# Gated edge MLP with a segment sum: TensorE's loop of two chunks, two edge buffers, bias presets on VectorE and ScalarE, edge distances on GpSimd

## The diff under test

TensorE no longer makes any bias; the helper operands for that and their set-up on GpSimd are gone. VectorE now presets both halves for chunks with s = 0, 1, 2, and for s = 3 the second half alone, and ScalarE writes the first half there, behind hidden. GpSimd works out the distances of the edges from the window's start, all but the first four chunks, in int32 instead of fp32. Without bias matmuls TensorE's steps differ only in the parity of the chunk, so its loop has two steps instead of four, and the edges use two buffers (two more for the first two chunks): a load starts once the first layer of two chunks earlier is done, where it was four.

```diff
 def load_x(j, s):
-    sp.dma_start(x_in[s][:, :], x_edges[:, bass.ds(j * SLOTS + s, 1), :]...).then_inc(x_loaded[s], 16)
+    slot = TURN + s if isinstance(j, int) and j == 0 and s < TURN else s % TURN
+    sp.dma_start(x_in[slot][:, :], x_edges[:, bass.ds(j * BODY + s, 1), :]...).then_inc(x_loaded[slot], 16)
...
 with sp.Fori(3, CHUNKS // BODY - 1) as j:
     for s in range(BODY):
-        sp.wait_ge(first_done, j * SLOTS + (s + 1 - SLOTS))
+        sp.wait_ge(first_done, j * BODY + (s + 1 - TURN))
         load_x(j, s)
-    sp.wait_ge(x_added, j)
-    load_nodes(j)
-    sp.wait_ge(rel_ready, j)
-    load_dst_t(j)
+        if s == 1:
+            sp.wait_ge(rel_ready, j - 1)
+            load_dst_t(j)
+            sp.wait_ge(x_added, j)
+            load_nodes(j)
...
 # GpSimd, behind its adds of a chunk
+if s == 1 and not (isinstance(b, int) and b == BLOCKS - 1):
+    relative(b + 1)
...
 # ScalarE, at the end of a step, behind hidden
+if s == 3 and exists(c + 2):
+    act.wait_ge(silu_ready, c + 1)
+    act.activation(p_second[s % 2][:, 0, :, :], bias_two[:, 0, :].rearrange("p (k d) -> p k d", k=1)
+                   .broadcast_to([P, 2 * TILES, D]), ACT.Copy).then_inc(odd_biased, 1)
...
 # VectorE
-presets = (s + 2) % BODY < PRESETS and exists(c + 2)
-if presets:
+presets = exists(c + 2)
+if presets and s != 3:
     dve.wait_ge(silu_ready, c + 1)
-    preset(s, 0, biased)
+    preset(s, 0, odd_biased if s % 2 else biased)
 gated(c, s)
 if presets:
     preset(s, 1, biased)
-if s == 3 and exists(c + 1):
-    dve.wait_ge(dst_t_in, j * 16 + 32)
-    relative(j + 1)
...
 # TensorE
 pe.sem_inc(second_begun, 1)
-for o in range(2 if s % BODY >= PRESETS else 0):
-    rows = slice(D * o, D * o + D)
-    for m in range(2):
-        pe.matmul(p_second[s % 2][D * m:D * m + D, o, :, :], bias_ones[rows, :],
-                  bias_rows[rows, :].rearrange("p (o n) -> p o n", o=1).broadcast_to([D, 2 * TILES, D]),
-                  start=True, stop=False, skip_group_check=True)
...
-with pe.Fori(0, CHUNKS // BODY - 1) as j:
-    for s in range(BODY):
-        c = j * BODY + s
+with pe.Fori(0, (CHUNKS - BODY) // TURN) as j:
+    for s in range(TURN):
+        c = j * TURN + s
         sums_of(c, s)
-        if (s + 2) % BODY < PRESETS:
-            pe.wait_ge(biased, presets(j, s + 2))
+        set_bias(j + 1, s)
         pe.wait_ge(gate_ready, c + 1)
-        second(s + 2, second_done)
+        second(s, second_done)
         pe.wait_ge(sums_staged, c + 1)
         pe.wait_ge(x_loaded[s], j * 16 + 32)
-        first(s + 4, first_done)
+        first(s, s, first_done)
```

More of the change, by code:

```diff
@@ L15 @@
 BODY = 4
-PRESETS = 3
 CHUNKS = -(-EDGES // (CHUNK * BODY)) * BODY
@@ L23 @@
 LEAD = 2
-SLOTS = 4
+TURN = 2
+SLOTS = 2 * TURN
 ZEROS = SUM_COLS // 3, SUM_COLS * 2 // 3
@@ L73, in build @@
         b1g1 = sb("b1g1", [P, 1])
-        bias_in = sb("bias_in", [P, D])
         bias_two = sb("bias_two", [P, 2, D])
[L76 to L79, removed]
         warm_rows = sb("warm_rows", [P, P], bf16)
@@ L94, in build @@
         dst_first = sb("dst_first", [P, CHUNKS], i32)
-        base = sb("base", [P, CHUNKS])
+        base = sb("base", [P, CHUNKS], i32)
         dst_starts = sb("dst_starts", [1, 2, CHUNKS], i32)
@@ L102, in build @@
         most_outside = sb("most_outside", [1, 1], i32)
-        rel = sb("rel", [P, CHUNKS, 2 * TILES])
+        rel = sb("rel", [P, CHUNKS, 2 * TILES], i32)
         target = sb("target", [P, 1, 2 * TILES])
@@ L125, in build @@
         iota_ready, consts = sem("iota_ready"), sem("consts")
-        warm_rows_ready, bias_ones_ready, bias_step = sem("warm_rows_ready"), sem("bias_ones_ready"), sem("bias_step")
+        warm_rows_ready = sem("warm_rows_ready")
         first_begun, second_begun, seg_begun = sem("first_begun"), sem("second_begun"), sem("seg_begun")
         sums_zero, sums_third_zero = sem("sums_zero"), sem("sums_third_zero")
-        rel_ready, rel_ended = sem("rel_ready"), sem("rel_ended")
+        first_rel_ready, rel_ready, rel_ended = sem("first_rel_ready"), sem("rel_ready"), sem("rel_ended")
         outside_step, outside_counted = sem("outside_step"), sem("outside_counted")
@@ L134, in build @@
         onehot_ready, msg_ready = sem("onehot_ready"), sem("msg_ready")
-        biased, bias_two_in, bias_in_ready, second_warm = (sem("biased"), sem("bias_two_in"), sem("bias_in_ready"),
-                                                           sem("second_warm"))
+        biased, odd_biased = sem("biased"), sem("odd_biased")
+        bias_two_in, second_warm = sem("bias_two_in"), sem("second_warm")
         w_biased = sem("sweep_biased")
@@ L208, in load_x @@
             def load_x(j, s):
-                sp.dma_start(x_in[s][:, :], x_edges[:, bass.ds(j * SLOTS + s, 1), :].rearrange("p a n -> p (a n)"))\
-                  .then_inc(x_loaded[s], 16)
+                slot = TURN + s if isinstance(j, int) and j == 0 and s < TURN else s % TURN
+                sp.dma_start(x_in[slot][:, :], x_edges[:, bass.ds(j * BODY + s, 1), :].rearrange("p a n -> p (a n)"))\
+                  .then_inc(x_loaded[slot], 16)
             def load_dst_t(j):
@@ L231, in _ @@
             for j in range(1, 3):
-                for s in range(SLOTS):
-                    sp.wait_ge(first_done, (j - 1) * SLOTS + s + 1)
+                for s in range(BODY):
+                    sp.wait_ge(first_done, j * BODY + s + 1 - TURN)
                     load_x(j, s)
-                sp.wait_ge(x_added, j)
-                load_nodes(j)
-                sp.wait_ge(rel_ready, j)
-                load_dst_t(j)
-            with sp.Fori(3, CHUNKS // SLOTS - 1) as j:
-                for s in range(SLOTS):
-                    sp.wait_ge(first_done, j * SLOTS + (s + 1 - SLOTS))
-                    load_x(j, s)
[L243 to L253, removed]
+                    if s == 1:
+                        sp.wait_ge(first_rel_ready, 1)
+                        wait(sp, rel_ready, j - 1)
+                        load_dst_t(j)
+                        sp.wait_ge(x_added, j)
+                        load_nodes(j)
+            with sp.Fori(3, CHUNKS // BODY - 1) as j:
+                for s in range(BODY):
+                    sp.wait_ge(first_done, j * BODY + (s + 1 - TURN))
+                    load_x(j, s)
+                    if s == 1:
+                        sp.wait_ge(rel_ready, j - 1)
+                        load_dst_t(j)
+                        sp.wait_ge(x_added, j)
+                        load_nodes(j)
+            for s in range(BODY):
+                sp.wait_ge(first_done, CHUNKS - BODY + s + 1 - TURN)
+                load_x(CHUNKS // BODY - 1, s)
+                if s == 1:
+                    sp.wait_ge(rel_ready, CHUNKS // BODY - 2)
+                    load_dst_t(CHUNKS // BODY - 1)
+                    sp.wait_ge(x_added, BLOCKS - 1)
+                    load_nodes(BLOCKS - 1)
             def chunk_work(c):
@@ L276, in _ @@
             pool.memset(warm_rows[:, :], 1.0).then_inc(warm_rows_ready, 1)
[L278 to L282, removed]
             pool.memset(fours[:, :], 4.0).then_inc(fours_ready, 1)
@@ L287, in _ @@
             pool.memset(sums[:, ZEROS[0]:ZEROS[1]], 0.0).then_inc(sums_zero, 1)
[L288 to L307, removed]
             pool.wait_ge(starts_in, 16)
@@ L327, in add_nodes, with relative @@
                 pool.tensor_tensor(sums[0:D, cols], sums[0:D, cols], x_t[:, :], ALU.add).then_inc(x_added, 1)
+            def relative(j):
+                chunks = bass.ds(j * BODY, BODY)
+                pool.wait_ge(dst_t_in, j * 16 + 16)
+                pool.tensor_tensor(rel[:, chunks, :], dst_t[:, chunks, :],
+                                   base[:, chunks].rearrange("p (c o) -> p c o", o=1).broadcast_to([P, BODY, 2 * TILES]),
+                                   ALU.subtract).then_inc(rel_ready, 1)
             def add(b, s):
@@ L343, in add @@
                                        staged[s % BODY][:, h, :], ALU.add).then_inc(sums_added, 1)
+                if s == 1 and not (isinstance(b, int) and b == BLOCKS - 1):
+                    if isinstance(b, int) and b == 0:
+                        pool.wait_ge(base_ready, 2)
+                    relative(b + 1)
                 if isinstance(b, int) and b == 0:
@@ L408, in step @@
                     first(s + 2, hidden_ready)
+                if s == 3 and exists(c + 2):
+                    if isinstance(j, int) and j == 0:
+                        act.wait_ge(bias_two_in, 16)
+                    act.wait_ge(silu_ready, c + 1)
+                    act.activation(p_second[s % 2][:, 0, :, :], bias_two[:, 0, :].rearrange("p (k d) -> p k d", k=1)
+                                   .broadcast_to([P, 2 * TILES, D]), ACT.Copy).then_inc(odd_biased, 1)
             pipeline(act, step)
@@ L471, in step @@
                         for o in range(2):
-                            preset(k, o, biased)
```

(61 more changed lines are left out.)

## What the kernel has to compute

```python
# x: (12500, 64) nodes; edge_attr_64: (400000, 64); dst is sorted
def mlp(e):
    h = silu(e @ W1 + b1);  h = silu(h @ W2 + b2)
    g = silu(e @ G1 + g1);  g = sigmoid(g @ G2 + g2)
    return h * g
summed = segment_sum(mlp(edge_attr_64), dst, 12500)
y = 2 * x + summed
out = (y - mean(y)) / sqrt(var(y) + 1e-5)      # over the 64 features
```

## Where the time went without the edit

| what | value |
|---|---|
| time, median of 3 (lowest to highest) | 943.79 us (942.43 to 944.37) |
| the profiled execution: time, span | 943.79 us, 941.9 us |
| busy: PE, ACT, DVE, POOL | 924.4, 888.4, 854.0, 483.9 us |
| VectorE's copy of a bias to PSUM (L454) | 588 of them, mean 690 ns |
| VectorE's distances (L507) | 98 of them, mean 183 ns |
| the bias matmuls (L638) | 392 of them, mean 376 ns |
| load of a chunk's edges | 392 of 256 KB, 2.7 us from issue to landing |
| granted TensorE clock, 100 to 900 us | 1.00 |

### Its profile

The page is one execution under the profiler, slowest core; times in us unless marked ns, Lnnn a source line. Parts: engine busy times, 40 slices in busy tenths (PEclk is TensorE's granted clock), DMA queues, the critical chain, the costliest instruction groups (busy, mean ns, idle before and its releaser), DMA issues.

```text
span 941.9 us, 99532 instructions
## 1 busy us (share of the span) xinstructions
PE 924.4 (98%) x41562; PEld 694.7 (74%) x41564; DVE 854.0 (91%) x1703; ACT 888.4 (94%) x1601; POOL 483.9 (51%) x1017
## 2 busy tenths in 40 slices
PE   7999999999999999999999999999999999999995
PEld 4777777777777777777777777777777777777775
DVE  8899999999999999999999999999999999999986
ACT  5999999999999999999999999999999999999985
POOL 7554545555454545555454545555554545455543
PEclk9999999999999999999999999999999999999998
DMA  4444444444444444444444444444444444444423
GB/s 134 119 118 123 118 118 116 119 122 120 118 116 121 120 121 116 118 118 123 121 116 118 117 124 118 118 116 119 122 120 118 116 120 122 120 116 118 118 59 140
DMA packets 81169, 111.41 MB, mean 118 GB/s; under 512 B 22529, under 2 KB 30977, under 8 KB 81154
## 3 DMA queue, kind: packets, MB, share of 16 engines
q1 hardware_dynamic: 80578, 111.03, 42.6%
q10 hardware_dynamic: 576, 0.16, 0.1%
HBM read 107.95 MB, written 3.21 MB: 118 GB/s over the span
## 4 chain that ended last, share of the span: by engine, by line
PE 95%; issue 2%; ACT 1%; DVE 1%; POOL 1%; POOLq 0%; DVEq 0%; ACTq 0%
PE p_second L646 39%; PE p_first L627 35%; PE p_first L658 19%; PE p_second L638 2%; POOL y L200 1%; ACT hidden L385 0%; DVE p_second L454 0%; PE p_first L605 0%; PE p_second L612 0%; ACT silu L389 0%; DVE onehot L442 0%; ACT gate L390 0%; DVE msg L449 0%; PE p_second L747 0%; POOLq L60 0%
## 5 line engine op out<-in xcount | busy, mean ns | idle before, releaser
L342 POOL TENSOR_TENSOR sums<-sums,staged 128x48 f32 x784 | 295.9, 377 | 416.1 <-ACT staged L402 318.3
L646 PE MATMUL p_second<-w2g,hidden 64*64 64x64 f32 x25088 | 452.8, 219 | 4.8 <-issue 3.4
L454 DVE COPY p_second<-bias_two 128x512 f32<-128x512 f32 x588 | 405.2, 690 | 46.1 <-ACT silu L389 46.0
L385 ACT ACTIVATE hidden<-p_first,b1g 128x1024 f32<-128x1024 f32 x392 | 434.3, 1108 | 2.1 <-PE p_first L627 2.1
L646 PEld LDWEIGHTS p_second<-w2g,hidden 64*64 64x64 f32 x25088 | 427.1, 135 | 9.9 <-issue 6.6
L627 PE MATMUL p_first<-x_in,w1g 64*64 64x512 f32 x3136 | 419.2, 591 | 0.0
L658 PEld LDWEIGHTS p_first<-onehot,msg 64*64 64x64 f32 x12544 | 252.3, 134 | 223.5 <-issue 213.2
L449 DVE SCALAR_TENSOR_TENSOR msg<-gate,silu 128x512 f32<-128x512 f32 x392 | 268.4, 685 | 16.3 <-ACT gate L390 3.0
L658 PE MATMUL p_first<-onehot,msg 64*64 64x48 f32 x12544 | 259.4, 216 | 3.0 <-ACT gate L390 1.2
L389 ACT ACTIVATE silu<-p_second 128x512 f32<-128x512 f32 x392 | 233.3, 595 | 6.4 <-PE p_second L646 6.4
L390 ACT ACTIVATE gate<-p_second 128x512 f32<-128x512 f32 x392 | 238.3, 608 | 0.0
(11 more groups left out here) (55 smaller groups left out, 85.6 us busy)
## 6 DMA issues: line engine op xcount, KB each, us to landing
x_in<-x_edges SPq DMA_DIRECT2D x392, 256.0 KB, 2.7
x_t<-x_nodes SPq DMA_DIRECT2D x98, 32.0 KB, 2.4
out<-y SPq DMA_DIRECT2D x14, 224.0 KB, 2.4
dst_t<-dst_tiles SPq DMA_DIRECT2D x98, 16.0 KB, 2.1
dst_first<-dst_firsts SPq DMA_DIRECT2D x2, 98.0 KB, 3.4
w1g<-w_first ACTq DMA_DIRECT2D x1, 64.0 KB, 3.3
bias_two<-b_second ACTq DMA_DIRECT2D x1, 64.0 KB, 3.6
w2g<-w_second ACTq DMA_DIRECT2D x1, 32.0 KB, 3.7
```

The lines of the kernel that those rows point to most:

```text
L342: pool.tensor_tensor(sums[:, bass.ds(at[h], WINDOW)], sums[:, bass.ds(at[h], WINDOW)], staged[s % BODY][:, h, :], ALU.add).then_inc(sums_a ...
L385: act.activation(hidden[s % 2][:, :, :], p_first[s % 2][:, :, :], ACT.Silu, bias=b1g1[:, 0:1])\
L454: dve.tensor_copy(p_second[s % 2][:, o, :, :], bias_two[:, o, :].rearrange("p (k d) -> p k d", k=1) .broadcast_to([P, 2 * TILES, D])).then ...
L646: last = pe.matmul(p_second[s % 2][D * h:D * h + D, o, t, :], hidden[s % 2][rows, h, edges], w2g2[rows, :], start=False, stop=True, skip_g ...
```

## Timing with the edit

The edit cost 2.8% of the run time.

The changed kernel took 970.67 us (median of four runs, 966.12 to 975.56) against 944.08 us before (942.43 to 945.51): a ratio of 1.0283, 95% interval 1.0219 to 1.0348. It is slower by 26.6 us. Its four runs fall into two pairs, 966.12 and 967.21, and 974.13 and 975.56; the experiment that puts GpSimd's set-up later comes back to that. The profiled run is one of the upper pair (974.13 us, span 972.3 us). ScalarE's copy stands in the step of s = 3 and fills the bias of the chunk whose second layer comes next, that of chunk c+2.

The account below looks back on a forecast made before the run. Two loops of 2.26 us a step, TensorE's work and hidden to hidden, were taken to bound the kernel. Copy against saving +0.11, VectorE +0.05: 0.16 x 97 = +15 us, predicted 958 us, 8 chances in 10 between 934 and 972.

Parts of the forecast that it names:

- the main mechanism: ScalarE's copy between one hidden and the next: that step becomes about 2.57 us, 0.31 over 2.26.
- the saving: TensorE's bias matmuls removed: 0.20 us less per round of four chunks, 9.04 instead of 9.24 us.
- The forecast's own rival: ScalarE: copy fits into its 4 x 0.15 us, 0.20 us per round saved, 925 us; faster by over 0.2%: 0.20.
- The copy's price: ScalarE's copy of 512 elements: 0.48 us, about half of the 0.97 from silu to staged.
- VectorE's lateness: VectorE's seventh copy per round, silu 0.48 us late once: presets hold TensorE up by another 0.05 us per round.
- all that the prediction called free: Two edge buffers should do (3.4 us available, loads take 2.7); distances on GpSimd and the shorter loop should change nothing.

## Looking back

### Why the prediction came out as it did

The prediction was 958 us, within 934 to 972, and slower with a chance of 0.73. The time was 970.67 us. The direction and the main mechanism held: a copy on ScalarE that stands on the path TensorE waits for. The change of 26.6 us (from the median of the kernel before's four runs) was almost twice the forecast 14, because the saving was put too high and one more wait and the start were put at nothing.

**The main cause.** ScalarE's copy of a bias into PSUM stands between one hidden and the next on a path that TensorE waits for: hidden, 0.11 us, segment sum, staged, hidden. That path and TensorE's own work both take 2.26 us a step. The copy makes hidden follow hidden after 2.60 us, and the segment sums after 2.57 instead of 2.26. With the copy alone left out of the changed kernel a round of four chunks took 9.214 us instead of 9.491: 0.277 us a round, 26.6 us in 96 rounds, and the kernel took 939.4 us, under the 944 of before. The start was not delayed in that run; with the copy in and the start kept from being delayed too the kernel took 966.0 us, again 26.6 more. That this is also the whole slowdown, 26.6 us, is chance: the other terms below happen to come out near nothing together. The forecast's own rival was that the copy fits into ScalarE's four times 0.15 us of slack and the kernel gets down to 925 us. It falls with the one step of 2.57 us in each round, which the slack of the other three did not shorten.

**The copy's price was right to 0.04 us.** Forecast: the step becomes 2.57 us, from 1.00 + 0.97 + 0.14 us of ScalarE's own pace and 0.48 for the copy; these add up to 2.59, not 2.57. Measured: 0.99 + 0.96 + 0.13 and 0.52 for the copy, 2.60 us from hidden to hidden, and 2.57 us between the segment sums. The Trainium skill, "ScalarE: Activation LUTs", section "What ACT_TABLE_LOAD costs", gives an ACTIVATE with immediate scale and bias 186 ns + 0.833 ns per element and says that back-to-back ones overlap by about 93 ns; for 512 elements that makes an estimate of 0.61 us of length and 0.52 us from start to start. The trace agrees: 0.60 us of length, 0.52 us from the copy's start to silu's.

**The saving was mis-sized.** Forecast: the bias matmuls' 0.20 us a round comes off in full. Measured: left out of the kernel before by themselves they gave 0.134 us a round (9.233 to 9.099). The step of TensorE that they lengthened was also the time in which VectorE caught up; without them the segment sum of s = 0 starts 0.21 us behind hidden instead of 0.11, and 0.33 us behind its message (medians).

**TensorE's second wait was not seen.** The prediction took TensorE's shorter loop and its waits for free. Since two engines now preset, the odd steps wait for two counters, which puts one more register instruction, with a wait on it, between the segment sum and the second layer: 0.54 us instead of 0.45. With that wait gone (and ScalarE's copy out) a round took 9.068 us instead of 9.214. In the changed kernel some of it runs while TensorE is held up anyway, behind the copy and behind a late message; no run has the copy without the second wait, so its price there is not measured.

**VectorE's lateness was about the right size, but it does not add.** Forecast: 0.05 us a round. In the changed kernel the segment sum of s = 1 starts 0.92 us behind the first layer instead of 0.86, behind a late message. With one of the seven VectorE copies left out that delay went, the odd step's wait came out in full, and the round fell by only 0.015 us.

From the kernel before to the changed one the rounds of four chunks make a ladder, in us: 9.233, without the bias matmuls 9.099, with the changed layout but neither ScalarE's copy nor the second wait 9.068, with the second wait 9.214, with the copy 9.491. The step from 9.099 to 9.068 holds all that the prediction called free (two edge buffers, the loop of two, distances on GpSimd) and VectorE's seventh copy; together they are worth -0.03 us. With four buffers and the loop of four steps put back in the changed kernel a round took 9.495 us. The steps of the ladder hold in this order alone, as the delays overlap. The terms forecast 0.11 + 0.05 = 0.16 us a round, over 97 rounds 15.5 us, which makes 959 us where the prediction says 958; the measured difference is 0.258, or 24.8 us in 96 rounds.

**The start was not looked at.** Taking the bias set-up off GpSimd moved its clamp (2.8 us) and its long memset (3.6 us) forward to where VectorE starts. When GpSimd's clamp begins first, VectorE's clamp of four columns takes 5.94 us instead of 0.17, and everything behind it is late: silu of chunk 4 at 28.4 us instead of 20.4. When VectorE is first, by 0.15 to 0.25 us in three traces, its clamp takes 0.17 us. The 8.0 us between the two starts are about the distance between the changed kernel's runs at 966 to 967 and at 974 to 976 us; with GpSimd made to wait, all four runs lay between 964.6 and 966.4. The runs at 966 and 967 us left no trace, so that VectorE was first in them is inferred. Against the kernel before, whose chunk 4 comes at 22.15 us, the start costs 6.3 us in the one case and gives 1.8 back in the other. The Trainium skill, "SBUF — State Buffer", section "Who interferes with whom", says that copies and tensor_scalar in a two-port mode of VectorE contend with GpSimd, that whoever is first holds the shared ports for its whole instruction, and that the other blocks. The traces agree in who was first and in the end: 12.09 us for VectorE's clamp, 12.06 for the memset. They show more than one instruction's length, though: GpSimd's clamp ended at 8.52 us, its memset had started at 8.48, and VectorE's clamp ended behind both. That the ports are what is held comes from the page; the runs show only the order and the times.

### What to carry to other kernels

When two loops have the same length, work moved off the one onto the other must fit into the other's slack in that step, not into its average idle time: ScalarE had 0.15 us in the step and was given 0.52. Price a hand-over between engines with its waits as well: each further counter that the busiest engine waits for in its own order can cost as much as the work that was taken off it (here 0.146 us a round against 0.134). When set-up work is removed, look at what moves forward into its place; a run-to-run spread in two steps, as here 966 and 975 us, can come from a race between engines.

### What the runs showed that I had not expected

- One more register instruction with a wait on it, ahead of a group of matmuls, cost TensorE 0.09 us a step where nothing else held it: 0.54 against 0.45 us from the segment sum's start to the second layer's.
- A VectorE clamp of 4 columns took 5.94 us beside two queued GpSimd instructions and ended with the second. The kernel before has the same later on, with fp32 output: the clamp of 388 columns started at 13.39 us, took 2.65 and ended at 16.04, just after GpSimd's memset (15.82). Where the memset had ended before, as in both runs without ScalarE's copy, the clamp of 388 columns took 0.35 us.
- A held start also cost clock: TensorE idled for 6.9 us (6.6 to 13.5), and from 13.4 to 19 us it was granted 0.55 of full speed, about the lower of its two levels (1.2 and 2.4 GHz), while in the kernel before the same stretch had 1.00. One group of second-layer matmuls took 1.98 us there instead of 1.16 (the same group in the kernel before).
